# Eigenvectors read from lanes copied by ScalarE, and attention's mask added by VectorE

### Which function is being tuned?

```python
def _L0_gnn_ref(features, A, W1, b1, W2, b2):
    deg = jnp.sum(A, axis=0) + jnp.sum(A, axis=1) - jnp.diagonal(A)
    d_inv_sqrt = jnp.where(deg > 0, jax.lax.rsqrt(deg), 0.0)
    L = jnp.diag(deg) - A
    L_norm = d_inv_sqrt[:, None] * L * d_inv_sqrt[None, :]
    _, U = jnp.linalg.eigh(L_norm)                  # 512 x 512
    agg = jnp.einsum('mn,bnd->bmd', U.T, features)
    h = jax.nn.relu(agg @ W1 + b1)
    return jnp.einsum('nm,bmd->bnd', U, h @ W2 + b2)

def _L3_gnn_ref(x, adj_mask, Wqkv, Wo):             # one head, C = 128, T = 512
    q, k, v = jnp.split(x @ Wqkv, 3, axis=-1)
    scores = jnp.einsum('btd,bsd->bts', q, k) / jnp.sqrt(C) + adj_mask
    scores = jnp.where(causal, scores, -1e30)
    y = jnp.einsum('bts,bsd->btd', jax.nn.softmax(scores, axis=-1), v)
    return y @ Wo
...
x = x + _L0_gnn_ref(h, adj, ...)   # then L1 (graph and LSTM), L2 (graph and batch norm), L3
```

### What was edited?

In `vectors_from_factors` ScalarE copies one lane after another from the interleaved factors into contiguous tensors, and VectorE reads the copies. The pivot sum at each row is formed from the neighbours' reciprocal pivots times minus e squared instead of reciprocals of the row's own. The block that holds the twist is summed once at the finest level and then pairwise. The four scans of each direction become one scan over the four groups in a row. In attention VectorE subtracts the mask while it takes the scores out of their bank into a tensor of its own, and the minimum and the exponential read that tensor; scores have two banks instead of three, the weighed values two instead of one, and TensorE weighs tile n-4 before it turns tile n-2.

```diff
             def _(act):
-                act.wait_ge(sq,1)
-                nc.scalar.activation(sc(Y),sc(NRM),ACT.Sqrt).then_inc(rt,1)
+                def lane_of(dst, dr, l):
+                    nc.scalar.copy(dst[:],fac[dr][:,:,l,:].rearrange("p r g -> p g r")).then_inc(copied,1)
+                for dr in range(2): lane_of(lane[dr],dr,0)
+                for l in range(1,LANES):
+                    for dr in range(2):
+                        act.wait_ge(swept,2*l-1+dr)
+                        lane_of((g0,g1)[dr],1-dr,l)
+                    if l==1:
+                        act.wait_ge(sq,1)
+                        nc.scalar.activation(sc(Y),sc(NRM),ACT.Sqrt).then_inc(rt,1)
                 for t in range(NT):
...
-                k.inc(nc.vector.reciprocal(g0[:],fac[0][:,:,0,:].rearrange("p r g -> p g r")))
-                k.inc(nc.vector.reciprocal(g1[:],fac[1][:,:,0,:].rearrange("p r g -> p g r")))
+                k.inc(nc.vector.memset(g0[:,:,0:1],0.0)); k.inc(nc.vector.memset(g1[:,:,N-1:N],0.0))
+                ne2=lr2
+                link(nc.vector.scalar_tensor_tensor(out=ne2[:],in0=ek[:,0:N,0],scalar=-1.0,in1=ek[:,0:N,0],op0=ALU.mult,op1=ALU.mult))
+                inner=ne2[:,1:N].unsqueeze(1).broadcast_to([P,NT,N-1])
+                v.wait_ge(copied,1)
+                k.inc(nc.vector.tensor_tensor(g0[:,:,1:N],lane[0][:,:,0:N-1],inner,ALU.mult))
+                v.wait_ge(copied,2)
+                k.inc(nc.vector.tensor_tensor(g1[:,:,0:N-1],lane[1][:,:,1:N],inner,ALU.mult))
                 v.wait_ge(step,k.at())
                 link(nc.vector.tensor_tensor(g0[:],g0[:],g1[:],ALU.add))
-                link(nc.vector.tensor_tensor(g0[:],g0[:],d[:].unsqueeze(1).broadcast_to([P,NT,N]),ALU.add))
+                link(nc.vector.tensor_tensor(g0[:],g0[:],d[:].unsqueeze(1).broadcast_to([P,NT,N]),ALU.subtract))
                 for g in range(NT):
-                    k.inc(nc.vector.tensor_scalar(g0[:,g],g0[:,g],lam[:,g:g+1],None,ALU.subtract))
+                    k.inc(nc.vector.tensor_scalar(g0[:,g],g0[:,g],lam[:,g:g+1],None,ALU.add))
...
+                for l in range(LANES-1,0,-1):
+                    nb=1<<l-1; coarse=ind[:,:,nb:2*nb]
+                    if l==LANES-1: link(nc.vector.tensor_reduce(coarse,hot[:].rearrange("p g (b r) -> p g b r",b=nb),AX.X,ALU.add))
+                    else: link(nc.vector.tensor_tensor(coarse,ind[:,:,2*nb:4*nb:2],ind[:,:,2*nb+1:4*nb:2],ALU.add))
                 def sweep(l):
-
                     for dr in range(2):
-
+                        if l: v.wait_ge(copied,2*l+1+dr)
                         rat=(g0,g1)[dr]
-                        k.inc(nc.vector.scalar_tensor_tensor(out=rat[:],in0=fac[1-dr][:,:,l,:].rearrange("p r g -> p g r"),scalar=1.0/PIVOT,in1=ek[:,dr:N+dr,l].unsqueeze(1).broadcast_to([P,NT,N]),op0=ALU.min,op1=ALU.mult))
+                        src=lane[1-dr] if l==0 else rat
+                        k.inc(nc.vector.scalar_tensor_tensor(out=rat[:],in0=src[:],scalar=1.0/PIVOT,in1=ek[:,dr:N+dr,l].unsqueeze(1).broadcast_to([P,NT,N]),op0=ALU.min,op1=ALU.mult))
                     v.wait_ge(step,k.at())
                     for rat in (g0,g1):
                         k.inc(nc.vector.tensor_scalar(rat[:],rat[:],RATIO_CAP,-RATIO_CAP,ALU.min,ALU.max))
                     v.wait_ge(step,k.at())
-                    for g in range(NT):
-                        k.inc(nc.vector.tensor_tensor_scan(lane[0][:,g,:],g0[:,g,:],hot[:,g,:],0.0,ALU.mult,ALU.add))
-                        k.inc(nc.vector.tensor_tensor_scan(lane[1][:,g,::-1],g1[:,g,::-1],hot[:,g,::-1],0.0,ALU.mult,ALU.add))
-                    v.wait_ge(step,k.at())
+                    row=lambda a: a[:].rearrange("p g r -> p (g r)")
+                    nc.vector.tensor_tensor_scan(row(lane[0]),row(g0),row(hot),0.0,ALU.mult,ALU.add).then_inc(swept,1)
+                    nc.vector.tensor_tensor_scan(row(lane[1])[:,::-1],row(g1)[:,::-1],row(hot)[:,::-1],0.0,ALU.mult,ALU.add).then_inc(swept,1)
+                    v.wait_ge(swept,2*l+2)
...
-                    C,V_,I=cz[:,:,0:nb],cv[:,:,0:nb],ind[:,:,0:nb]
+                    C,V_,I=cz[:,:,0:nb],cv[:,:,0:nb],ind[:,:,nb:2*nb]
...
-                    k.inc(nc.vector.tensor_reduce(I,hot[:].rearrange("p g (b r) -> p g b r",r=2*h),AX.X,ALU.add))
...
-        scores_ps=lambda n: psum[2+n%3]
+        scores_ps=lambda n: psum[2+n%2]
         turned_ps=lambda n: psum[5+n%2]
+        z_ps=lambda b: psum[(4,7)[b%2]]
...
                 def scores(n):
                     b,t=divmod(n,NT)
-                    if n>=3: pe.wait_ge(S["probs"],n-2)
-                    nc.tensor.matmul(scores_ps(n)[:,0:w(t)],neg_id[:],am[:,t,0:w(t)],start=True,stop=False)
+                    if n>=2: pe.wait_ge(S["s_sb"],n-1)
                     if t==0: pe.wait_ge(S["g_sb"],b+1)
-                    nc.tensor.matmul(scores_ps(n)[:,0:w(t)],gT[:,b%2,t*P:(t+1)*P],hT[:,b%2,0:w(t)],start=False,stop=True).then_inc(S["s_ps"],1)
...
-                        if b: pe.wait_ge(S["added"],b*NT)
+                        if b>=2: pe.wait_ge(S["added"],(b-1)*NT)
                     pe.wait_ge(S["pT_sb"],n+1)
                     for s in range(t+1):
-                        ins=nc.tensor.matmul(psum[7][:,t*P:(t+1)*P],pT[:,n%3,s*P:(s+1)*P],vo[:,b%3,s*P:(s+1)*P],start=s==0,stop=s==t)
+                        ins=nc.tensor.matmul(z_ps(b)[:,t*P:(t+1)*P],pT[:,n%3,s*P:(s+1)*P],vo[:,b%3,s*P:(s+1)*P],start=s==0,stop=s==t)
...
                     if n<TILES: scores(n)
                     if t==0 and b+1<B: features(b+1)
                     if t==2 and b+1<B: project(b+1)
+                    if n>=4: weigh(n-4)
                     if 0<=n-2<TILES: turn(n-2)
-                    if n>=4: weigh(n-4)
...
-                        nc.scalar.activation(pr[:,n%3,0:w(t)],scores_ps(n)[:,0:w(t)],ACT.Exp,bias=least[:,b,t:t+1],scale=-1.0,accum_out=total[:,b,t:t+1]).then_inc(S["probs"],1)
+                        nc.scalar.activation(pr[:,n%3,0:w(t)],masked[:,n%3,0:w(t)],ACT.Exp,bias=least[:,b,t:t+1],scale=-1.0,accum_out=total[:,b,t:t+1]).then_inc(S["probs"],1)
...
-                        nc.vector.scalar_tensor_tensor(out=X[:,t,b,:],in0=psum[7][:,t*P:(t+1)*P],scalar=inv[:,b,t:t+1],in1=X[:,t,b,:],op0=ALU.mult,op1=ALU.add).then_inc(S["added"],1)
-                nc.vector.tensor_scalar(neg_id[:],ident[:],-1.0,None,ALU.mult).then_inc(S["neg_id"],1)
...
                         v.wait_ge(S["s_ps"],n+1)
-                        nc.vector.tensor_reduce(least[:,b,t:t+1],scores_ps(n)[:,0:w(t)],AX.X,ALU.min).then_inc(S["least"],1)
+                        if n>=3: v.wait_ge(S["probs"],n-2)
+                        nc.vector.scalar_tensor_tensor(out=masked[:,n%3,0:w(t)],in0=am[:,t,0:w(t)],scalar=-1.0,in1=scores_ps(n)[:,0:w(t)],op0=ALU.mult,op1=ALU.add).then_inc(S["s_sb"],1)
+                        v.wait_ge(S["s_sb"],n+1)
+                        nc.vector.tensor_reduce(least[:,b,t:t+1],masked[:,n%3,0:w(t)],AX.X,ALU.min).then_inc(S["least"],1)
...
```

More of the change, by code:

```diff
@@ L921, in vectors_from_factors @@
         desc=sb1("row_desc",[P,N]); di=c.enter_context(nc.sbuf_tensor("row_int",[P,N],mybir.dt.int32))
-        s4=sb1("vec_small",[P,20,NT]); cz=sb1("cut_z",[P,NT,16]); cv=sb1("cut_v",[P,NT,16]); ind=sb1("block_of_twist",[P,NT,16]); sg=sb1("cut_sign",[P,16]); thr=sb1("deflate_at",[P,1]); lr=sb1("lam_row",[P,N]); lr2=sb1("lam_abs",[P,N])
-        step=sem("vec2_step"); io=sem("vec2_iota"); bc=sem("lam_bc"); sq=sem("norm2_ready"); rt=sem("norm_root"); zt_ready=sem("zt_ready"); zp=sem("z_ps")
+        s4=sb1("vec_small",[P,20,NT]); cz=sb1("cut_z",[P,NT,16]); cv=sb1("cut_v",[P,NT,16]); ind=sb1("block_of_twist",[P,NT,32]); sg=sb1("cut_sign",[P,16]); thr=sb1("deflate_at",[P,1]); lr=sb1("lam_row",[P,N]); lr2=sb1("lam_abs",[P,N])
+        step=sem("vec2_step"); io=sem("vec2_iota"); bc=sem("lam_bc"); sq=sem("norm2_ready"); rt=sem("norm_root"); zt_ready=sem("zt_ready"); zp=sem("z_ps"); copied=sem("lane_copied"); swept=sem("lane_swept")
         sc=lambda j: s4[:,j,:]
@@ L989, in _ @@
                 link(nc.vector.tensor_tensor(Zt[:],Zt[:],hot[:],ALU.subtract))
-                link(nc.vector.tensor_tensor(g0[:],Zt[:],Zt[:],ALU.mult))
-                nc.vector.tensor_reduce(sc(NRM),g0[:],AX.X,ALU.add).then_inc(sq,1)
+                link(nc.vector.tensor_tensor(lane[0][:],Zt[:],Zt[:],ALU.mult))
+                nc.vector.tensor_reduce(sc(NRM),lane[0][:],AX.X,ALU.add).then_inc(sq,1)
                 v.wait_ge(sq,1); v.wait_ge(rt,1)
@@ L1800, in attention @@
         sb1=lambda n,s: c.enter_context(nc.sbuf_tensor(n,s,F32))
-        am=sb1("adj_causal",[P,NT,N]); neg_id=sb1("neg_ident",[P,P]); wT=sb1("att_wT",[P,3*P]); Wqk=sb1("att_Wqk",[P,P]); Wvo=sb1("att_Wvo",[P,P])
-        hT=sb1("att_hT",[P,2,N]); gT=sb1("att_gT",[P,2,N]); vo=sb1("att_vo",[P,3,N]); pr=sb1("att_probs",[P,3,N]); pT=sb1("att_probsT",[P,3,N])
+        am=sb1("adj_causal",[P,NT,N]); wT=sb1("att_wT",[P,3*P]); Wqk=sb1("att_Wqk",[P,P]); Wvo=sb1("att_Wvo",[P,P])
```

(15 more changed lines are left out.)

### What did one profiled run look like?

How to read it: one execution, slowest core, us unless ns; L and a number is a source line. 1 busy time by engine, 2 the same in 40 slices (tenths; PEclk the granted TensorE clock), 3 DMA queues, 4 the chain that set the end, 5 groups by cost and what they waited for, 6 DMA issues and landing times. The chain is left out here.

```text
span 4866.9 us, 57326 instructions
## 1 busy us (share of the span) xinstructions
PE 3359.3 (69%) x10975; PEld 2165.4 (44%) x11002; DVE 3772.4 (78%) x24040; ACT 1560.0 (32%) x5434; POOL 11.6 (0%) x16
## 2 busy tenths in 40 slices
PE   4777777777777768887766666443007898998868
PEld 3555555566665557775322222221004443432346
DVE  7988889999899999998999999999984313323453
ACT  2444443333333333332322222000003316433543
POOL 0000000000000000000000000000000000000000
PEclk7555555555555555556988888666559999999979
DMA  0000000000000000000000000000001000000000
GB/s 9 1 1 1 1 1 1 1 1 1 1 1 1 1 1 1 1 1 1 1 1 1 1 1 1 1 0 1 0 20 41 1 0 0 0 0 0 0 9 27
DMA packets 14153, 16.13 MB, mean 3 GB/s; under 512 B 572, under 2 KB 10215, under 8 KB 13799
## 3 DMA queue, kind: packets, MB, share of 16 engines
q1 hardware_dynamic: 13798, 12.48, 0.9%
HBM read 8.28 MB, written 4.19 MB: 3 GB/s over the span
## 5 line engine op out<-in xcount | busy, mean ns | idle before, releaser
L231 PE MATMUL ps<-dot_parts,ones 128*128 128x2 f32 x766 | 224.2, 362 | 354.4 <-DVE dot_parts L407 353.3
L231 PEld LDWEIGHTS ps<-dot_parts,ones 128*128 128x128 f32 x766 | 191.4, 310 | 541.6 <-DVE dot_parts L407 540.9
L211 PE MATMUL ps<-ident,vectors 128*128 128x128 f32 x1148 | 344.2, 438 | 125.6 <-DVE vectors L460 125.6
L656 ACT ACTIVATE sturm_signs<-sturm_products,sign_bias 128x576 bf16<-128x576 f32 x160 | 124.0, 775 | 580.5 <-DVE products_mark L683 580.5
L277 ACT ACTIVATE refl<-ps,tiny 128x1 f32<-128x1 f32 x511 | 133.6, 261 | 519.6 <-PE ps L221 339.0
L1536 PE MATMUL ps<-h_features,WihT 128*128 128x512 f32 (+1 forms) x504 | 285.6, 725 | 11.5 <-ACT gates L1559 10.4
L356 DVE CUSTOM_DVE_ANT_0 products<-ps,UT 128x511 f32<-128x511 f32 (+58 forms) x589 | 257.7, 479 | 33.9 <-PE ps L211 30.2
L211 PEld LDWEIGHTS ps<-ident,vectors 128*128 128x128 f32 x1148 | 191.4, 213 | 158.6 <-DVE vectors L460 158.1
L356 DVE CUSTOM_DVE_ANT_0 products<-ps,U 128x499 f32<-128x499 f32 (+62 forms) x559 | 239.9, 470 | 26.5 <-PE ps L211 23.0
L291 ACT ACTIVATE vectors<-WihT,refl 128x4 f32<-128x4 f32 (+2 forms) x383 | 115.1, 300 | 429.5 <-DVE refl L413 376.0
L738 DVE TENSOR_TENSOR sturm_products<-x_times_p,e_times_p 128x64 f32<-128x64 f32 x1120 | 243.2, 217 | 0.0
(11 more groups left out here) (544 smaller groups left out, 9208.1 us busy)
## 6 DMA issues: line engine op xcount, KB each, us to landing
out_dram<-x SPq DMA_DIRECT2D x16, 256.0 KB, 2.3
adj<-in_adj_dram SPq DMA_DIRECT2D x1, 1024.0 KB, 5.3
l2w_in<-in_L_gnn_W_dram SPq DMA_DIRECT2D x2, 128.0 KB
Wqkv<-in_L_gnn_Wqkv_dram SPq DMA_DIRECT2D x1, 192.0 KB
L_gnn_W<-in_L_gnn_W_dram SPq DMA_DIRECT2D x2, 64.0 KB
L_gnn_Wg<-in_L_gnn_Wg_dram SPq DMA_DIRECT2D x2, 64.0 KB
x<-in_x_dram SPq DMA_DIRECT2D x4, 0.5 KB
L_gnn_Wo<-in_L_gnn_Wo_dram SPq DMA_DIRECT2D x1, 64.0 KB
```

Of the source, the lines that this page charges most:

```text
L211: ins=nc.tensor.transpose(XR[:,t*P:(t+1)*P],XG[:,t,X_:X_+1].broadcast_to([P,P]),ident[:])
L231: nc.tensor.matmul(dots(m),ones[:],dp[:],start=True,stop=True).then_inc(dot_ps,1)
```

### What were the times without the change?

| | before |
|---|---|
| time, median of 3 | 4875.9 us |
| profiled execution, its time | 4868.63 us |
| its span | 4866.9 us |
| VectorE busy, share of the span | 3772.4 us (78%) |
| TensorE busy | 3359.3 us (69%) |
| ScalarE busy | 1560.0 us (32%) |
| stretch 3416 to 3636 us (vectors from factors): VectorE, ScalarE, TensorE busy | 214.39, 0.20, 2.35 us |
| stretch 4690 to 4850 us (attention): TensorE, VectorE, ScalarE busy | 147.31, 66.72, 64.36 us |
| mean granted clock of TensorE in those two stretches | 0.50, 1.00 |

### What was expected?

The prediction took VectorE to pace the vector stage and TensorE to pace attention; 4875.9 less 50 for the vector stage and 40 for attention gave 4786 us, with a range of 4758 to 4812.

### What happened to the run time?

New time over old: 0.9819, so faster.

The kernel with the change takes 4788.07 us (median of 4 runs, 4787.55 to 4788.85), beside 4875.85 us for the kernel before: a ratio of 0.9819, interval 0.9802 to 0.9836, or 87.8 us less. The forecast was 4786.

The account below looks back on a forecast made before the run.

Parts of the forecast that it names:

- 50 from the vector stage: Vectors from factors: VectorE sets the pace, so work that leaves it shortens the stage; 50 us less in sum.
- 40 from attention: Attention: TensorE sets the pace; mask products leave it and part of its idle gaps goes; 40 us less in all.
- The copies of interleaved factors: Vector stage: two reciprocals, 25.9 us, become two ScalarE copies and two contiguous products, about 10 us; a gain of 16.
- The later copies: Vector stage: ScalarE's later copies hide behind the other scan and the small operations if they stay near 5 us.
- The ratio passes: Vector stage: twelve passes of 5.27 us read contiguous pivots, e still strided; gain between 0 and 36 us, taken as 24.
- Twist sums and scans: Vector stage: five twist reductions become one and four tiny adds, 8 us; two long scans for eight, 2 at most.
- the mask products: Attention: mask products leave TensorE, 2.15 us a batch over four widths, 34 us over 16 batches.
- idle time: Attention: weighing first and alternating output banks should give back part of TensorE's idle gaps, within the 40 us in all.
- the order of turning and weighing: Attention: weighing goes first and, with alternating output banks, should give back part of TensorE's idle gaps; no size of its own.
- The slower side: ScalarE copies of 12.9 us make VectorE wait 6 us in five levels, chain eats attention's gain: about 4895 us; chance 0.02.

### Why was the prediction right in its sum, and where its terms were off?

**The main cause.** The change saves 88 us in two places that do not touch each other. With the attention part alone the kernel took 4829.68 us beside 4877.22 (47.5 less), with the vector part alone 4835.55 (41.7 less). The forecast had it the other way round, 50 from the vector stage and 40 from attention, and its 4786 us came within 2 us of the measured 4788.07 because the two misses offset each other; that closeness is luck. In the vector stage VectorE sets the pace, and the stage went from 218.74 to 177.90 us. In attention TensorE does, and the stretch went from 182.3 to 134.8.

**The copies of interleaved factors.** The forecast let VectorE read lanes that ScalarE had copied, in place of two reciprocals of 12.95 us over the interleaved factors. It put a copy between 2.28 and 5.27 us, and its 10 us for two copies and a sum fit a copy of about 3.8, the middle. Each of the twelve takes 5.30 us for 2048 elements, the top of that range and just what VectorE's pass over the same stride takes (5.27). So the sum over both directions came after 12.3 us, not about 10, and this term gave 13.9 us instead of 16. ScalarE's copy of 512 contiguous elements out of PSUM takes 0.57 us in attention of the changed kernel, so the strided copy of four times as many costs more than twice as much per element.

**The later copies stay hidden.** The forecast had the ten later copies hide behind a scan and the small operations if they stay near 5 us. This held. A copy runs beside the upward scan (4.40 us) and the small operations; at the last four of the six levels (one for each lane) the second one ends 0.7 to 1.0 us before VectorE wants it. With faster ratio passes (e contiguous) a wait of 0.84 us for it appeared, so that the copies lie close under the path.

**The ratio passes.** Each of twelve passes forms ratios from a lane of the factors, 24 floats apart, and from e, the off-diagonal of the tridiagonal matrix, 6 floats apart. The change made the first contiguous. The forecast noted that e stays strided and took two thirds of the full relief of 36 us, 24; this is the term that was mis-sized most. A pass fell from 5.27 to 3.78 us, half of the way, and twelve gave 17.5 us. With e stored contiguously in the changed kernel a pass took 2.29 us and the stage lost another 15.0 us. With e contiguous in the kernel before, a pass kept its 5.27 us and the time was the same (ratio 1.0003). So the costs of two strided operands do not add: the factors, 24 floats apart, set 5.27 us alone, and behind them e, 6 floats apart, sets 3.78. That the width tells, and not which operand has it, is supported by one more row: one operation of the changed kernel reads e for both operands, 512 elements each, at that stride:

```profile
3420.19 1.09 DVE L966 SCALAR_TENSOR_TENSOR lam_abs<-e_lanes 128x512 f32<-128x512 f32 x1
```

With e contiguous it took 0.69 us. The stride costs 0.8 ns an element there, in both operands together, beside 0.7 in a ratio pass with e alone strided and 1.5 with the factors strided. The Trainium skill, page "SBUF — State Buffer", section "Door 1: The DMA port swizzle", says that every access that crosses to a new line of 16 bytes pays a penalty. The trace agrees that both strides cost; but 24 and 96 bytes both cross a line at every access, and they took 3.78 and 5.27 us beside 2.29, so one penalty for all does not fit these runs, and the measurement decides.

**Twist sums and scans.** One reduction and four tiny adds in place of five reductions, for the block that holds the twist: forecast 8, measured 7.9. Two long scans in place of eight short ones: forecast 2 at most, measured 1.7; a scan pays by the element, and starts of scans lie 4.34 us apart for 2048 elements and 1.12 for 512.

**Attention.** TensorE set the pace, as forecast, and VectorE took on the mask within its idle time. But the forecast gave 34 us to the mask products and 6 to idle time. In the middle of the stretch a batch fell from 10.98 to 7.79 us, 2.15 by the products (34 us over 16 batches) and 1.04 by idle time that went; over the stretch TensorE stood idle 16.0 us before and 4.2 after, so that this term gave 12 us, twice its forecast. With one output bank put back into the changed kernel, the rest as changed, attention took 159.0 us instead of 134.8 and the kernel 4813.44 us. So without the second bank the mask's move is worth 23 us, less than its own products, and the second bank brings the other 24. With one bank TensorE stands idle for 1.56 us a batch in front of the first weighing, until the adds have ended; in the kernel before it was 0.91 us. Three things can make it longer: TensorE comes to that point earlier, VectorE has the mask to do ahead of the adds, and in the new order a turning of 0.33 us stands behind the wait and no longer ahead of it. How much each contributes was not parted. With two banks the order of turning and weighing, which the forecast also credited, did nothing: with the old order the kernel took 4788.44 us.

**The slower side.** The forecast's way to end slower, about 4895 us, needed copies of 12.9 us and an attention chain that eats its gain. The copies took 5.30, and the longer chain (0.7 us more in front of the exponential) kept a weight load waiting some 0.25 us a batch. Its price was not worked out soundly either: five waits of 6 us and 18 us more for the first two copies take back 48 of the 50 us, which gives 4874 and not 4895. And two copies of 12.9 us would make VectorE wait some 14 us a level and not 6, as an estimate from the changed kernel: the first copy can start only at the end of the downward scan (3542.75), and VectorE wants the second 11.4 us later.

### What carries over to other kernels?

When an engine sheds work, look at the next wait for its slowest partner: here moving the mask products off TensorE brought 23 of attention's 47.5 us, and the other 24 came only with the second bank, which freed TensorE from the adds. When a pass reads two strided operands, making the worse one contiguous uncovers the other; mend both, or the gain stops half way. A copy by an idle engine pays even when it is as slow as the pass that it relieves, as long as it lies beside other work.

### What did the runs show of the hardware?

- One pass of VectorE over 2048 f32 elements: 2.29 us with both operands contiguous, 3.78 with one of them 6 floats apart, 5.27 with one 24 floats apart, whatever the other. ScalarE's copy at 24 floats: 5.30 us. One pass over 512 elements with both operands 6 floats apart: 1.09 us, beside 0.69 with both contiguous; both operands were the same data there, so two different ones at that stride were not measured.
- The granted clock in the back transform differed between profiles of code that no edit touched. The transform spanned 30.2 to 30.7 us in those of the whole change, of either half alone, of the single bank and of the old order, and 25.4 us in those of the kernel before and of both runs with e contiguous. The kernel's edit does not decide it: 30.2 us stood behind the old vector stage too, and 25.4 behind the changed one. The four experiments with 30.2 to 30.7 ran on one chip, the two with 25.4 on another, where the timed median of the kernel before itself was 4869.63 us and not 4877.22; whether the chip decides it was not tested. Only ratios of runs on one chip compare.
